# Exponentials from silu and a reciprocal, with the gate's softmax in PSUM, in an audio tower kernel

## What was changed

Both exponentials are computed from y = silu(v - 1), with v the score less its maximum: with u = v - 1, silu(u) = u / (1 + exp(-u)), so y / (u - y) = exp(u). ScalarE applies Silu with a bias of -1, VectorE forms u - y, its reciprocal and the product with y; the constant factor exp(-1) cancels in the normalisation. The attention's subtraction writes back into `pa`, as does the gate's, whose later products also lie in `pa`. The steps `odds`, `soft` and `godds` are new, some steps move to another q, `pe_v` waits for `soft`, and the six blocks that get along with three x3 banks are now q = 0 to 5 instead of the last three and the first three. `AHEAD` is empty, so the order of product, steps and low part within a block stays.

```diff
+        def scores(b):
+
+            return pa[b * TP:(b + 1) * TP, :].rearrange("p (a q) -> p a q", a=PT)[:, :, b * TP:b * TP + T]
...
                 if name == "exp":
                     act.wait_ge(s_dv, g * N_DV + DV["sub"])
                     for b in range(2):
-                        v = att[b * TP:(b + 1) * TP, :, b * TP:b * TP + T]
-                        nc.scalar.activation(v, v, ACT.Exp).then_inc(s_ac, 1)
+                        r = slice(b * TP, (b + 1) * TP)
+                        nc.scalar.activation(att[r, :, b * TP:b * TP + T], scores(b), ACT.Silu,
+                                             bias=minus[r, 0:1]).then_inc(s_ac, 1)
...
                 if name == "gexp":
                     act.wait_ge(s_dv, g * N_DV + DV["gsub"])
-                    nc.scalar.activation(ex[0:TT], ex[0:TT], ACT.Exp).then_inc(s_ac, 1)
+                    nc.scalar.activation(ex[0:TT].rearrange("p a e -> p (a e)"), pa[0:TT, 0:PT * NE], ACT.Silu,
+                                         bias=minus[0:TT, 0:1]).then_inc(s_ac, 1)
...
+            nc.vector.memset(minus[:], -1.0)
...
+            logit, weight = (pa[0:TT, k * PT * NE:(k + 1) * PT * NE].rearrange("p (a e) -> p a e", a=PT) for k in range(2))
...
                         dve.wait_ge(s_dv, base + DV["sub"] - 3 + b)
-                        nc.vector.tensor_tensor(att[r, :, b * TP:b * TP + T], sc,
-                                                mx[r, :].unsqueeze(2).to_broadcast([TP, PT, T]),
+                        nc.vector.tensor_tensor(scores(b), scores(b), mx[r, :].unsqueeze(2).to_broadcast([TP, PT, T]),
                                                 ALU.subtract).then_inc(s_dv, 1)
-                if name == "v":
+                if name == "odds":
+
                     dve.wait_ge(s_ac, g * 8 + AC["exp"])
                     for b in range(2):
                         r = slice(b * TP, (b + 1) * TP)
+                        nc.vector.scalar_tensor_tensor(scores(b), scores(b), -1.0, att[r, :, b * TP:b * TP + T],
+                                                       ALU.add, ALU.subtract).then_inc(s_dv, 1)
+                    for b in range(2):
+                        dve.wait_ge(s_dv, base + DV["odds"] - 3 + b)
+                        nc.vector.reciprocal(scores(b), scores(b)).then_inc(s_dv, 1)
+                if name == "soft":
+                    for b in range(2):
+                        r = slice(b * TP, (b + 1) * TP)
+                        w = att[r, :, b * TP:b * TP + T]
+                        dve.wait_ge(s_dv, base + DV["odds"] - 1 + b)
+                        nc.vector.tensor_tensor(w, w, scores(b), ALU.mult).then_inc(s_dv, 1)
+                    for b in range(2):
+                        r = slice(b * TP, (b + 1) * TP)
+                        dve.wait_ge(s_dv, base + DV["soft"] - 4 + b)
                         nc.vector.tensor_reduce(sm[r, :], att[r, :, b * TP:b * TP + T], AX_X,
                                                 ALU.add).then_inc(s_dv, 1)
-                    dve.wait_ge(s_dv, base + DV["v"] - 2)
+                    dve.wait_ge(s_dv, base + DV["soft"] - 1)
                     nc.vector.reciprocal(rs[:], sm[:]).then_inc(s_dv, 1)
-                    dve.wait_ge(s_dv, base + DV["v"] - 1)
+                if name == "v":
+                    dve.wait_ge(s_dv, base + DV["soft"])
                     dve.wait_ge(s_pe, g * 8 + 4)
                     nc.vector.tensor_tensor(v_sb[:], pa[:].rearrange("p (a o) -> p a o", a=PT),
...
-                    nc.vector.tensor_tensor(ex[0:TT], score[0:TT, :, 0:NE],
-                                            top[0:TT, :, 0:1].to_broadcast([TT, PT, NE]),
+                    nc.vector.tensor_tensor(logit, logit, top[0:TT, :, 0:1].to_broadcast([TT, PT, NE]),
                                             ALU.subtract).then_inc(s_dv, 1)
...
+                if name == "godds":
+                    k = DV["godds"]
+                    dve.wait_ge(s_ac, g * 8 + AC["gexp"])
+                    nc.vector.scalar_tensor_tensor(logit, logit, -1.0, ex[0:TT], ALU.add, ALU.subtract).then_inc(s_dv, 1)
+                    dve.wait_ge(s_dv, base + k - 2)
+                    nc.vector.reciprocal(logit, logit).then_inc(s_dv, 1)
+                    dve.wait_ge(s_dv, base + k - 1)
+                    nc.vector.tensor_tensor(weight, ex[0:TT], logit, ALU.mult).then_inc(s_dv, 1)
                 if name == "comb":
-                    dve.wait_ge(s_dv, base + DV["taken"])
-                    dve.wait_ge(s_ac, g * 8 + AC["gexp"])
+                    dve.wait_ge(s_dv, base + DV["godds"])
                     k = DV["comb"]
-                    nc.vector.tensor_tensor(mask[0:TT], mask[0:TT], ex[0:TT], ALU.mult).then_inc(s_dv, 1)
+                    nc.vector.tensor_tensor(logit, mask[0:TT], weight, ALU.mult).then_inc(s_dv, 1)
                     dve.wait_ge(s_dv, base + k - 3)
-                    nc.vector.tensor_reduce(gsum[0:TT], mask[0:TT], AX_X, ALU.add).then_inc(s_dv, 1)
+                    nc.vector.tensor_reduce(gsum[0:TT], logit, AX_X, ALU.add).then_inc(s_dv, 1)
                     dve.wait_ge(s_dv, base + k - 2)
                     nc.vector.reciprocal(grs[0:TT], gsum[0:TT]).then_inc(s_dv, 1)
                     dve.wait_ge(s_dv, base + k - 1)
-                    nc.vector.tensor_tensor(comb[0:TT], mask[0:TT], grs[0:TT].unsqueeze(2).to_broadcast([TT, PT, NE]),
+                    nc.vector.tensor_tensor(comb[0:TT], logit, grs[0:TT].unsqueeze(2).to_broadcast([TT, PT, NE]),
                                             ALU.mult).then_inc(s_dv, 1)
...
-            NAMES = ("var1", "xn1", "sub", "v", "h2", "var2", "xn2", "top", "gsub", "taken", "comb")
+            NAMES = ("var1", "xn1", "sub", "odds", "soft", "v", "h2", "var2", "xn2", "top", "gsub", "taken", "godds", "comb")
...
-                    hidden(g, q)
-                    if attention:
-                        for name in NAMES:
-                            if q == RUN[name]:
-                                dve_step(g + 1, name)
-                    if q >= LO_LAG:
-                        low_part(g, q - LO_LAG)
-                    elif prev:
-                        low_part(g - 1, NQ - LO_LAG + q)
+                    for part in AHEAD.get(q, ORDERED) if attention else ORDERED:
+                        if part == "product":
+                            hidden(g, q)
+                        elif part == "low" and (q >= LO_LAG or prev):
+                            low_part(g if q >= LO_LAG else g - 1, (q - LO_LAG) % NQ)
+                        elif part == "steps" and attention:
+                            for name in NAMES:
+                                if q == RUN[name]:
+                                    dve_step(g + 1, name)
...
-                    pe.wait_ge(s_dv, base + DV["sub"])
+                    pe.wait_ge(s_dv, base + DV["soft"])
...
-X3_SLOT = [q % X3_SLOTS for q in range(NQ - 6)] + [0, 1, 2, 0, 1, 2]
+X3_SLOT = [0, 1, 2, 0, 1, 2] + [(q + 3) % X3_SLOTS for q in range(NQ - 6)]
...
-       "pe_score": 13, "pe_v": 15, "sub": 13, "exp": 15, "v": 16, "pe_out": 19, "h2": 19, "var2": 20,
-       "rstd2": 21, "xn2": 22, "pe_x2T": 24, "x2T": 24, "pe_gate": 25, "score": 25, "top": 25, "gsub": 25,
-       "taken": 26, "gexp": 26, "comb": 27, "pe_combT": 30, "combT": 30}
+       "pe_score": 13, "sub": 13, "exp": 14, "odds": 14, "soft": 15, "pe_v": 17, "v": 17, "pe_out": 19,
+       "h2": 19, "var2": 20, "rstd2": 21, "xn2": 22, "pe_x2T": 24, "x2T": 24, "pe_gate": 25, "score": 25, "top": 25,
+       "gsub": 25, "gexp": 26, "taken": 26, "godds": 27, "comb": 28, "pe_combT": 30, "combT": 30}
+
+ORDERED = ("product", "steps", "low")
+AHEAD = {}
```

More of the change, by code:

```diff
@@ L78 @@
 N_LO = {0: 1, 1: 2, Y: 4, 2: 5, 3: 6}
-N_DV = 47
+N_DV = 56
 def audio_tower(nc, x, tgrid, wt, bias, wq, wk, wvt, wgt, ffw, out):
@@ L149, in audio_tower @@
         x2n = sb("x2n", [P, GT])
-        ex = sb("ex", [P, PT, NE])
+        mask = sb("mask", [P, PT, NE])
         h_tok = sb("h_tok", [P, PT, D])
@@ L159, in audio_tower @@
         mhalf = sb("mhalf", [P, PT])
+        ex = sb("ex", [P, PT, NE])
         eps = sb("eps", [P, PT])
+        minus = sb("minus", [P, 1])
         mx = sb("mx", [P, PT])
@@ L167, in audio_tower @@
         top = sb("top", [P, PT, 8])
-        mask = sb("mask", [P, PT, NE])
         spare = sb("spare", [P, 4])
@@ L810, in dve_step @@
                         r = slice(b * TP, (b + 1) * TP)
-                        sc = pa[r, :].rearrange("p (a q) -> p a q", a=PT)[:, :, b * TP:b * TP + T]
-                        nc.vector.tensor_reduce(mx[r, :], sc, AX_X, ALU.max).then_inc(s_dv, 1)
+                        nc.vector.tensor_reduce(mx[r, :], scores(b), AX_X, ALU.max).then_inc(s_dv, 1)
                     for b in range(2):
                         r = slice(b * TP, (b + 1) * TP)
-                        sc = pa[r, :].rearrange("p (a q) -> p a q", a=PT)[:, :, b * TP:b * TP + T]
```

(9 more changed lines are left out.)

## What the kernel has to compute

```python
h = tok(x, W, b)
xf = layernorm(h)
scores = (xf @ Wq.T) @ (xf @ Wk.T).T         # per sequence, 63 x 63
attn = softmax(scores, axis=1)                # over the queries
h = h + attn @ (xf @ Wv.T)
xf = layernorm(h)
gate = xf @ w_gate.T                          # 64 experts
top_vals, top_idx = top_k(gate, 6)
comb[top_idx] = softmax(top_vals)
routed = sum_e comb[e] * ((silu(xf @ w1[e].T) * (xf @ w3[e].T)) @ w2[e])
shared = (silu(xf @ w_sg.T) * (xf @ w_su.T)) @ w_sd.T
out = h + routed + shared
```

## The kernel as it stood

| what | value |
|---|---|
| time, median of 3 runs | 1796.17 us (1795.3 to 1796.34) |
| the profiled execution: its time, its span | 1796.19 us, 1794.4 us |
| PE busy | 1716.7 us (96%) |
| VectorE (DVE) busy | 1324.5 us (74%) |
| GpSimd (POOL) busy | 981.5 us (55%) |
| ScalarE (ACT) busy | 841.2 us (47%) |
| granted TensorE clock, mean | 0.991 |

### One profiled run, no edit

How to read it: one execution, slowest core, us unless ns; L and a number is a source line. 1 busy time by engine, 2 the same in 40 slices (tenths; PEclk the granted TensorE clock), 3 DMA queues, 4 the chain that set the end, 5 groups by cost and what they waited for, 6 DMA issues and landing times.

```text
span 1794.4 us, 30454 instructions
## 1 busy us (share of the span) xinstructions
PE 1716.7 (96%) x7912; PEld 1400.7 (78%) x7912; DVE 1324.5 (74%) x2983; ACT 841.2 (47%) x1475; POOL 981.5 (55%) x1108
## 2 busy tenths in 40 slices
PE   5999999999989999999999999999999999999998
PEld 4888888888767878787877878787777878787787
DVE  7888888888557676777777686777767677777765
ACT  2111111111045655555656655556656656555654
POOL 5666666655135555555555555555555545455555
PEclk9999999999999999999999999999999999999999
DMA  3001101000044545454544545454544554454453
GB/s 93 28 27 32 33 27 29 27 9 11 13 102 99 124 105 117 101 127 101 121 101 101 121 112 114 97 127 104 117 104 97 121 122 105 102 119 112 104 119 81
DMA packets 104360, 157.16 MB, mean 88 GB/s; under 512 B 11180, under 2 KB 101548, under 8 KB 104336
## 3 DMA queue, kind: packets, MB, share of 16 engines
q1 hardware_dynamic: 104336, 156.87, 37.4%
HBM read 146.49 MB, written 10.32 MB: 87 GB/s over the span
## 4 chain that ended last, share of the span: by engine, by line
PE 63%; issue 18%; DVE 11%; POOL 5%; DMA 1%; ACT 1%; DVEq 0%; POOLq 0%; SPq 0%; ACTq 0%
PE u_ps L940 6%; PE u_ps L942 6%; PE u_ps L941 6%; POOL scaled L489 5%; PE x_ps L1079 4%; PE x_ps L1073 4%; PE x_ps L1083 4%; PE y_ps L1115 4%; PE x_ps L1074 4%; PE y_ps L1113 4%; PE y_ps L1112 4%; PE x_ps L1087 4%; PE x_ps L1080 4%; PE u_ps L962 3%; DVE hid_lo L896 2%
## 5 line engine op out<-in xcount | busy, mean ns | idle before, releaser
L489 POOL TENSOR_TENSOR scaled<-sig,cbb 128x504 f32<-128x504 f32 x512 | 657.3, 1287 | 594.6 <-ACT sig L612 444.6
L891 DVE TENSOR_TENSOR x_ps<-x_ps,scaled 128x504 f32<-128x504 f32 x512 | 351.3, 686 | 338.2 <-POOL scaled L489 335.3
L612 ACT ACTIVATE sig<-x_ps 128x504 f32<-128x504 f32 x544 | 322.1, 592 | 271.8 <-PE x_ps L1083 221.8
L618 ACT ACTIVATE hid_hi<-x_ps 128x504 fp32r<-128x504 f32 x544 | 321.9, 592 | 231.5 <-DVE x_ps L891 211.1
L896 DVE TENSOR_TENSOR hid_lo<-x_ps,hid_hi 128x504 fp32r<-128x504 f32 x544 | 364.3, 670 | 0.6
L1079 PE MATMUL x_ps<-x_hi,w_hi 128*128 128x504 f32 x544 | 219.2, 403 | 48.2 <-DVE hid_lo L896 48.1
L1073 PE MATMUL x_ps<-x_hi,w_hi 128*128 128x504 f32 x544 | 232.2, 427 | 0.0
L1083 PE MATMUL x_ps<-x_lo,w_hi 128*128 128x504 f32 x544 | 215.2, 396 | 0.0
L1074 PE MATMUL x_ps<-x_hi,w_lo 128*128 128x504 f32 x544 | 214.3, 394 | 0.0
L1113 PE MATMUL y_ps<-hid_hi,w_lo 128*128 128x504 f32 x544 | 214.0, 393 | 0.0
L1115 PE MATMUL y_ps<-hid_lo,w_hi 128*128 128x504 f32 x544 | 213.8, 393 | 0.2 <-DVE hid_lo L896 0.2
(11 more groups left out here) (128 smaller groups left out, 2488.4 us busy)
## 6 DMA issues: line engine op xcount, KB each, us to landing
cbb<-routing_weights SPq DMA_DIRECT2D x254, 504.0 KB, 6.4
chunk<-ffw SPq DMA_DIRECT2D x16, 408.0 KB, 3.2
h_tokens<-h_sb SPq DMA_DIRECT2D x63, 64.0 KB, 1.5
out<-y_sb SPq DMA_DIRECT2D x32, 126.0 KB
h_tok<-h_tokens SPq DMA_DIRECT2D x30, 126.0 KB
ws_raw<-wt SPq DMA_DIRECT2D x4, 512.0 KB, 4.9
routing_weights<-combT SPq DMA_DIRECT2D x32, 63.0 KB, 2.1
cbb<-routing_weights SPq DMA_DIRECT2D x8, 126.0 KB, 2.9
```

The lines of the kernel that those rows point to most:

```text
L489: nc.gpsimd.tensor_tensor(scaled[:, q % 2, :], sig[:, q % 2, :], cbb[:, k % 2, (q - 2) % BATCH, :], ALU.mult).then_inc(s_sc, 1)
L612: nc.scalar.activation(sig[:, q % 2, :], x1_ps[:, q % 2, 0:GT], ACT.Silu).then_inc(s_silu, 1)
L618: nc.scalar.activation(hid_hi[:, k, :], x3_ps[:, X3_SLOT[q], 0:GT], ACT.Copy).then_inc(s_hi, 1)
L891: nc.vector.tensor_tensor(hid, hid, factor, ALU.mult).then_inc(s_h, 1)
```

## Measured

New time over old: 1.0237, so slower.

| | time, median | runs | ratio to before |
|---|---|---|---|
| before | 1795.89 us | 1795.3 to 1796.34, 4 runs | |
| after | 1838.07 us | 1836.06 to 1841.16, 4 runs | 1.0237, 95% interval 1.0219 to 1.0254 |

The account below looks back on a forecast made before the run. TensorE was taken to bound the FFN stage, idling only where VectorE had not freed an x3 bank. 2.2 us more a group, 33 us over fifteen groups, and 5 us in group 0 gave 1834 us, range 1800 to 1850.

Parts of the forecast that it names:

- The reciprocal: Large reciprocals in the attention's odds and the gate on VectorE: about 8.5 ns an element, 2.2 us each.
- The rival: New VectorE reciprocals: 34 ns fixed, 1.04 ns an element; both stalls go, about 1755 us; chance of faster 0.22.
- The gain from the table loads: Near the attention's exponential VectorE idles 3.59 us while ScalarE loads two tables at 1283 ns; all loads are removed.
- TensorE's waits: Stalls for x3 banks in a group: 3.9 us instead of 0.9 at the attention, 1.3 instead of 2.1 at the gate.
- The sum for the attention: Odds hold VectorE 5.3 us, following step adds 1.9, x3 ring slack about 2.4; 3.9 us of stall expected.
- a slack of 2.4 us in the ring of banks: Steady state of the x3 banks: about 2.4 us said to be left before TensorE stalls at the attention.
- By groups the sum: 2.2 us more a group, 33 us over fifteen groups, and net 5 us more for serial group 0.
- The step for group 0: Serial group 0: 9 us of VectorE work against some 3 to 5 us of table loads, net 5 us more.

## Afterwards

### Why the prediction was right in the total and wrong in its parts

The forecast was slower, 1834 us in a range of 1800 to 1850; measured were 1838.07 us. The main cause of the slower time is the length of the three large reciprocals on VectorE, 1742 to 1767 ns each: with a multiplication in their place, and all else left, the kernel took 1766.04 us, 72 us less. They are paid in full because VectorE frees the banks that TensorE waits for, and between its own steps and the blocks' products there is little idle time in that part of a group.

The account, from runs of the kernels before and after and of three in between:

| kernel | median us | step |
|---|---|---|
| before | 1795.89 | |
| before, with silu for both exponentials, so without the table loads | 1736.27 | -58 (against 1794.59 for before, measured beside it) |
| after, with short operations for all three reciprocals | 1766.04 | +30 |
| after, with short operations for the attention's two | 1788.83 | +23 |
| after | 1838.07 | +49 |

- The reciprocal was priced from a four-element one of 177 ns: 34 ns above an assumed fixed cost of 143, so 8.5 ns an element and 2.2 us each (by these figures it would be 2.3). Right in kind, too high in size: the large ones took 1742 ns at 252 elements and the small one 178 ns at four, 6.3 ns an element, against about 1.05 for a subtraction or a product (418 ns at 252 elements, 691 at 512). The fixed part is then some 153 ns, and the ten ns that were missing in it, spread over four elements, made the error. The Trainium skill, on the page "VectorE: DVE Perf Modes", section "First, the fixed hardware budget", states that `Reciprocal` runs as an iterated divide with a repeat count of 8. The same page of the Trainium skill, section "Specifications", gives VectorE 0.96 GHz. By both figures eight cycles an element would be, as an estimate, 8.3 ns, and about 2.2 us for 252 with the fixed part. The trace agrees that it costs several times a simple operation and disagrees with eight cycles, since 6.3 ns are six.
- The rival, a reciprocal with a fixed cost and 1.04 ns an element, is refuted by the 1742 ns of one with 252 elements. Its time, 1755 us, was a fair figure for what it assumed: with short operations the kernel took 1766 us.
- The gain from the table loads was the worst step. The prediction credited them with the 0.9 us wait of TensorE at the attention alone and gave the 2.1 us wait at the gate to a long row of VectorE steps. With the loads alone taken out, both waits went, and 58 us with them. At the gate the loads had delayed GpSimd's products so that they fell on two of VectorE's, which then took 864 and 1166 ns in place of 410 and 425; that is 1.2 us of the 2.1. And the 2.1 us wait had cost clock: eight of fourteen groups, with a part at 1.2 in place of 2.4 GHz behind it, took about 1.5 us more than the other six.
- TensorE's waits were forecast at 3.9 us a group at the attention and at 1.3 us at the gate. Measured were 2.83 (1.90 and 0.93) and 1.03 us (0.62 and 0.41), and one of 0 to 0.86 us ahead of the attention that was not forecast. The sum for the attention doesn't close: its terms, a block of 5.3 us and a step of 1.9 us less a slack of 2.4 us in the ring of banks, make 4.8 and not 3.9 us, and the slack stood on no measured row. With the block at 4.4 us and the step at 1.9 us, the measured 2.8 us leave a slack of about 3.5 us, an estimate. The mechanism, a block of odds between a product and the low part that frees a bank, is the one that the trace shows: 4.4 us from the end of the product to the start of that low part. What the prediction did not see is that a third of it is no bank wait: TensorE works in order, and the product v now stands behind the softmax.
- By groups the sum was 2.2 us in each of the fifteen that have the next group's attention beside them, and 5 us for the serial start, in which group 0 computes its own attention. Measured were 1.65 us in each of groups 1 to 14 (23.1 us), and for group 0 with its serial start 20.4 us where 7.2 had been forecast.
- The step for group 0 failed. It set 3 to 5 us of saved table loads against 9 us of VectorE's work. The work was sized about right, 5.5 us for the softmax and 2.7 for the gate, but there were no loads to save on the serial chain: the kernel before loads no table between the first stage and the first products of group 0, and with all the loop's loads taken out that stretch ended at 498.9 in place of 498.8 us. The serial start became 10.7 us longer: 0.7 us were there before the attention; 5.5 us are the softmax's new operations; 4.5 us, which the prediction left out, lie behind it, where the product v now waits for the softmax. TensorE idled for 7.7 us ahead of that product and the granted clock fell to 0.81 in those 20 us; with more filling matmuls there it stayed at 1.00 and 2.5 of these 4.5 us went.
- The blocks of group 0 took another 9.7 us. The moved window of three banks was left out of the sum. It made TensorE wait 7.1 us before its filling matmuls instead of filling the wait with them, and with the old bank order group 0 was 6.5 us shorter and the whole about 5 us.
- So it is luck that the total came within 4 us: the reciprocal was too dear and the gain from the loads too small, which made the forecast too slow, and the loss in group 0 was 13 us too small, which made it too fast.
- The 30 us between the kernel before without its loads and the kernel after with short operations hold the nine VectorE operations a group that the change adds (three of them shortened), the gate's move to PSUM, the new places of the steps and the bank order; only the last was measured by itself. The two profiled executions are 32.5 us apart, 6.7 us of it up to the first products of group 0, 8.3 us in group 0 and 17.6 us in groups 1 to 14. How they divide between the operations and their places stays open.

### What to carry to other kernels

Price an operation per element before moving work to it, and from two sizes in the same trace where there are two: what a function saves on an idle engine is no gain if its replacement is long on the engine that frees the buffers. A table load on a half-idle ScalarE is not free when silu stands at the head of a chain of three engines; run the kernel once with the loads alone removed, since that also tells what the idea could bring at most. When slots or steps are moved for the loop, read the first, serial iteration again: its filling work and its waits may no longer fit together.

### What the runs showed of the hardware that was not expected

- Reciprocals on VectorE cost 6.3 ns an element: 178 ns for 4 elements, 1742 ns for 252 on 64 partitions, 1767 ns for 256 on 126 partitions.
- 60 table loads of 1283 ns (62 in the kernel before, two without the exponentials), 77 us of an engine that was busy for 47% of the span, cost 58 us of kernel time. The Trainium skill, on the page "ScalarE activation tables: per-element evaluation and per-set limits", section "What a function is on this engine", gives 1283 ns for such a load. The trace agrees. The Trainium skill, on the page "ScalarE: Activation LUTs", section "What ACT_TABLE_LOAD costs", adds about 1380 ns of drain to a switch. Here a load began within 0.02 us of the end of the activation ahead of it, and the next activation within 0.02 us of the load's end, so this kernel shows no such part.
- A subtraction of 126x256 on VectorE with both inputs in SBUF took 1476 ns in the median beside GpSimd's products and 414 ns where GpSimd was idle; with one input in PSUM it took 421 ns beside them.
- The clock is no reliable sign of where time goes: the kernel after with the old bank order ran its groups at 1.00 and took 1832.8 us, the kernel before had 0.991 and took 1795.9 us.
